# Transposing normalised tiles 4 to 16 by DMA instead of on TensorE, in a layer with Gaussian attention and a wide FFN

**Profile.** How to read it: one execution, slowest core, us unless ns; L and a number is a source line. 1 busy time by engine, 2 the same in 40 slices (tenths; PEclk the granted TensorE clock), 3 DMA queues, 4 the chain that set the end, 5 groups by cost and what they waited for, 6 DMA issues and landing times.

```text
span 605.1 us, 7565 instructions; the slowest of 8 cores (602.1 to 605.1 us)
## 1 busy us (share of the span) xinstructions
PE 581.1 (96%) x2896; PEld 273.4 (45%) x2896; DVE 171.1 (28%) x312; ACT 142.7 (24%) x238; POOL 52.1 (9%) x38
## 2 busy tenths in 40 slices
PE   0699999999999999999999999999999999999997
PEld 0345546554444444444444444444444444444443
DVE  3777605443202120303021221203030211213033
ACT  1357643110141213030312112030302122120300
POOL 2000109960000000000000000000000000000000
PEclk9999999999999999999999999999999999999999
DMA  7974447009960000710800044071000000112034
GB/s 163 249 217 140 63 78 129 12 2 157 151 109 1 0 1 0 119 21 2 140 0 1 0 64 76 1 106 34 1 0 1 0 1 1 74 67 104 36 128 151
DMA packets 19107, 39.33 MB, mean 65 GB/s; under 512 B 1408, under 2 KB 3456, under 8 KB 19072
## 3 DMA queue, kind: packets, MB, share of 16 engines
q0 software_dynamic: 11440, 20.97, 22.1%
q1 hardware_dynamic: 7200, 17.83, 8.5%
q10 hardware_dynamic: 432, 0.05, 0.1%
HBM read 51.43 MB, written 8.39 MB: 99 GB/s over the span
## 4 chain that ended last, share of the span: by engine, by line
PE 94%; DMA 4%; DVE 1%; issue 0%; DVEq 0%; ACT 0%; ACTq 0%; SPq 0%
PE pb L285 37%; PE pb L267 37%; PE pb L248 9%; PE pb L209 9%; DMA acc<-xp 4%; PE pb L230 2%; PE pb L197 1%; DVE xntm L339 0%; DVE st L320 0%; DVE acc L376 0%; DVEq L322 0%; DVE nw L331 0%; ACT vt L396 0%; DVE rs L335 0%; DVE nw L333 0%
## 5 line engine op out<-in xcount | busy, mean ns | idle before, releaser
L267 PE MATMUL pb<-xn,w1p 128*128 128x512 bf16 x1024 | 223.5, 379 | 0.0
L285 PE MATMUL pb<-w2p,hid 128*128 128x512 bf16 x1024 | 223.5, 379 | 0.0
L376 DVE TENSOR_TENSOR acc<-pb,acc 128x512 f32<-128x512 f32 x128 | 88.5, 692 | 353.5 <-PE pb L285 353.5
L436 ACT ACTIVATE hid<-pb,b_sb 128x512 bf16<-128x512 f32 x128 | 87.9, 687 | 354.8 <-PE pb L267 354.8
L267 PEld LDWEIGHTS pb<-xn,w1p 128*128 128x128 bf16 x1024 | 100.3, 98 | 120.7
L285 PEld LDWEIGHTS pb<-w2p,hid 128*128 128x128 bf16 x1024 | 100.1, 98 | 120.9
L209 PE MATMUL pb<-win_sb,xn 128*128 128x512 bf16 x272 | 63.3, 387 | 0.0
L248 PE MATMUL pb<-wout_sb,att 128*128 128x512 bf16 x256 | 55.7, 379 | 0.0
L209 PEld LDWEIGHTS pb<-win_sb,xn 128*128 128x128 bf16 x272 | 26.4, 100 | 29.4 <-issue 2.0
L248 PEld LDWEIGHTS pb<-wout_sb,att 128*128 128x128 bf16 x256 | 25.0, 98 | 29.5
L176 POOL TENSOR_TENSOR acc<-acc,b_sb 128x1024 f32<-128x1024 f32 x16 | 37.0, 2345 | 0.0
(11 more groups left out here) (26 smaller groups left out, 64.5 us busy)
## 6 DMA issues: line engine op xcount, KB each, us to landing
acc<-xp SPq DMA_DIRECT2D x16, 512.0 KB, 5.4
w1p<-w POOLq DMA_DIRECT2D x4, 2048.0 KB, 17.0
w2p<-w POOLq DMA_DIRECT2D x4, 2048.0 KB, 16.6
out<-acc SPq DMA_DIRECT2D x32, 256.0 KB, 2.1
win_sb<-wint POOLq DMA_DIRECT2D x2, 1024.0 KB, 23.0
wout_sb<-woutt POOLq DMA_DIRECT2D x1, 2048.0 KB, 17.0
xh<-xp SPq DMA_DIRECT2D x1, 512.0 KB, 5.3
b_sb<-b2t SPq DMA_DIRECT2D x1, 512.0 KB, 6.2
```

What stands on the lines that cost most here:

```text
L267: mm = pe.matmul(pb[4 + g1 % 4][:, :], w1p[p % 2][:, col:col + 128], xn[:, dc * TOK + c * 512:dc * TOK + (c + 1) * 512], start=(dc == 0), ...
L285: mm = pe.matmul(pb[g2 % 4][:, :], hid[i % 2][:, b * 512 + tt * 128:b * 512 + (tt + 1) * 128], w2p[p % 2][:, b * 1024 + gq * 512:b * 1024 ...
L376: v.tensor_tensor(dst, pb[g2 % 4][:, :], dst, op=ALU.add).then_inc(s_fin, 1)
L436: sc.activation(hid[i % 2][:, b * 512:(b + 1) * 512], pb[4 + g1 % 4][:, :], AF.Relu, bias=b1_sb[:, blk:blk + 1]).then_inc(s_relu, 1)
```

**Starting point.**

| | us |
|---|---|
| time before, median of 3 (lowest to highest) | 606.79 (606.65 to 606.86) |
| the profiled execution | 606.71 |
| its span, slowest core | 605.1 |
| TensorE busy (matmul) | 581.1, 96% of the span |
| VectorE busy | 171.1, 28% |
| ScalarE busy | 142.7, 24% |
| GpSimd busy | 52.1, 9% |
| of TensorE: 1024 + 1024 matmuls of the FFN | 223.5 + 223.5 |
| of TensorE: 272 matmuls of the values | 63.3 |
| of TensorE: 136 transpositions | 11.6 |

**Computes.**

```python
def reference(x, input_weights, output_weight, w1, b1, w2, b2):    # x: 4 x 4096 x 1024
    xn = (x - mean(x)) / sqrt(var(x) + 1e-5)                       # over the last axis
    v = xn @ input_weights.T                                       # 8 heads of 128
    attended = einsum('hqk,bhkd->bhqd', gaussian_probs, v)         # fixed probs, no softmax
    attn = attended @ output_weight.T
    ffn = relu(xn @ w1 + b1) @ w2 + b2                             # width 4096
    return x + attn + ffn
```

**Change tried.** The tiles 0 to 3 keep the old way. Each of the tiles 4 to 16 is transposed by one DMA on the SP queue, from `xntm` in SBUF into `xn` in SBUF, with a semaphore of its own. The DMA of tile t-3 is issued behind the load of tile t, and those of the last three tiles behind all loads. TensorE's values wait for that semaphore, VectorE waits for it before it overwrites a buffer of the ring, and the thirteen groups of transpositions on TensorE and copies on ScalarE are gone. ScalarE computes the roots at the same places as before.

```diff
--- before.py
+++ after.py
@@ -42,6 +42,8 @@
 PW = WID // NPIECE
 PB = PW // 128
 
+
+XT = 4
 VORDER = [(t, gq) for gq in range(2) for t in range(4)] + [(t, gq) for t in range(4, NT) for gq in range(2)]
 
 
@@ -108,6 +110,7 @@
     s_iota, s_g, s_pexp, s_prob = sem("s_iota"), sem("s_g"), sem("s_pexp"), sem("s_prob")
     s_var, s_r0, s_xn = sem("s_var"), sem("s_r0"), sem("s_xn")
     s_xt, s_xfm = sem("s_xt"), sem("s_xfm")
+    s_xd = [sem(f"s_xd{i}") for i in range(XT, NT)]
     s_vmm, s_vev = sem("s_vmm"), sem("s_vev")
     s_amm, s_ata, s_atd = sem("s_amm"), sem("s_ata"), sem("s_atd")
     s_omm, s_xb, s_y = sem("s_omm"), sem("s_xb"), sem("s_y")
@@ -118,10 +121,20 @@
 
         @block.sync
         def _(sync):
+            def transpose_out(t):
+                sync.wait_ge(s_xn, t + 1)
+                sync.dma_start_transpose(
+                    xn.rearrange("p (c n) -> p c n", c=8)[:, :, t * 128:(t + 1) * 128],
+                    xntm[t % 4][:, :]).then_inc(s_xd[t - XT], 16)
+
             for t in range(NT):
                 if t >= 2:
                     sync.wait_ge(s_x[t - 2], 16)
                 sync.dma_start(xin(t)[:, :], xp[t * 128:(t + 1) * 128, :]).then_inc(s_x[t], 16)
+                if t >= XT + 3:
+                    transpose_out(t - 3)
+            for t in range(NT - 3, NT):
+                transpose_out(t)
             sync.dma_start(b2_sb[:, :], b2t[:, :]).then_inc(s_b2, 16)
 
             for og in range(32):
@@ -200,7 +213,10 @@
 
             def values(i):
                 t, gq = VORDER[i]
-                pe.wait_ge(s_xfm, t + 1)
+                if t < XT:
+                    pe.wait_ge(s_xfm, t + 1)
+                else:
+                    pe.wait_ge(s_xd[t - XT], 16)
                 if t == 0:
                     pe.wait_ge(s_win[gq], 16)
                 if i >= 4:
@@ -217,7 +233,6 @@
                 pe.wait_ge(s_vev, 2 * (4 * c + 5))
                 if c == 0:
                     pe.wait_ge(s_prob, 4)
-                    pe.wait_ge(s_xfm, NT)
                 for h in range(NH):
                     a = 8 * c + h
                     k, r = h % 4, REACH[h % 4]
@@ -292,10 +307,7 @@
             transposes(0)
             done = 0
             for i, (t, gq) in enumerate(VORDER):
-                if gq == 0 and t + 1 < 4 or i in (5, 7):
-                    done += 1
-                    transposes(done)
-                elif t >= 4 and gq == 0 and t + 2 < NT:
+                if gq == 0 and t + 1 < XT:
                     done += 1
                     transposes(done)
                 values(i)
@@ -334,8 +346,10 @@
                 v.drain()
                 v.tensor_mul(r, r, q)
                 v.drain()
-                if t >= 4:
+                if 4 <= t < XT + 4:
                     v.wait_ge(s_xt, t - 3)
+                elif t >= XT + 4:
+                    v.wait_ge(s_xd[t - 4 - XT], 16)
                 v.tensor_scalar(xntm[t % 4][:, :], xin(t)[:, :], mv[:, 2 * t:2 * t + 1], r,
                                 op0=ALU.subtract, op1=ALU.mult).then_inc(s_xn, 1)
 
@@ -418,11 +432,12 @@
             rstd(1)
             done = 0
             for i, (t, gq) in enumerate(VORDER):
-                if gq == 0 and t + 1 < 4 or i in (5, 7) or t >= 4 and gq == 0 and t + 2 < NT:
+                if gq == 0 and t + 1 < XT or i in (5, 7) or t >= 4 and gq == 0 and t + 2 < NT:
                     done += 1
                     if done + 1 < NT:
                         rstd(done + 1)
-                    xn_out(done)
+                    if done < XT:
+                        xn_out(done)
                 value_out(i)
                 if 12 <= i < 20 and i % 2 == 0:
                     kernel_row((i - 12) // 2)
```

**Forecast.** The prediction took TensorE to bound the kernel nearly everywhere (busy 96% of the span, 94% of the chain of waits). It summed 606.8 - 5.7 (transpositions) + 0.4 (first wait) = 601.5 us, range 600 to 640.

**After the run.** New time over old: 1.0154, so slower.

With the change the kernel takes 616.41 us (614.79 to 617.09), the kernel before 606.72 us in the same comparison: a ratio of 1.0154, 95% interval 1.0141 to 1.0167. It is slower by 9.7 us.

What follows compares the result with a forecast made beforehand.

Steps and rivals of the forecast that it cites:

- What TensorE saves: Value stage: thirteen groups of eight transpositions leave TensorE, 13 x 0.44 = 5.7 us, all on the path.
- The duration of a transposing DMA: SP queue, value stage: a 256 KB transposition goes like a 512 KB x load, landing in 5.4 us, and fits.
- the 8.5 us that it has: Value stage: three tiles, 10.4 us, less about 2 us for reciprocal root and normalisation; only 5 to 6 for tiles 5 and 6.
- The short first wait: A short first wait for a transposing transfer in the value stage, put at 0.4 us and added to the time.
- The strongest way to the slower side: x-load queue: transpositions at casting-load pace, 5.75 us per 256 KB; period 3.90 to 5.75, 24 us lost, 631 us; chance 0.4.
- The estimate of 10.5 us a tile: Value stage: eight 128x128 DMA transpositions at 1309 ns one after another, time near 690 us; no chance of its own.
- the overlap: Value stage: the transfer hides behind three tiles' work, with DMA shares 0.69 at 30 to 40 us, 0.63 at 40 to 50.
- the range of 600 to 640 us: Whole kernel time, around 601.5 us; chances 0.5 faster, 0.08 within 0.2%, 0.42 slower.

**Why the prediction was wrong.**

**The main cause.** The change made the kernel 9.7 us slower (616.41 against 606.72 us) because the transposing DMAs of the last tiles, from tile 12 or 13 on, meet the 2 MB casting load of the output weights, which GpSimd issues at about 61 us. Each transposition is 1,056 packets of about 256 bytes, 66 on each DMA engine. Beside the load every one of them (31 ns) alternates with a packet of the load (195 ns): from 68 to 75 us the counts are 531 and 532. That makes 66 x 226 ns = 14.9 us by estimate; some 4 us pass before the first of them moves. So 256 KB that land in 3.9 us before that load take 17.8 us beside it, TensorE stops for 13.1 us on the slowest core, and its clock falls to 1.2 GHz, which costs 2.7 us more. With that load cut to an eighth and as many matmuls as before the kernel took 602.60 us, 0.64% faster than before (ratio 0.9921 to 0.9951).

**What TensorE saves: right.** The prediction took 0.44 us for a tile's eight transpositions and 13 x 0.44 = 5.7 us in all. With the change a tile takes 3.46 us where it took 3.90.

**The duration of a transposing DMA: right away from that load.** It was to go like a load of x, 5.4 us, within the 8.5 us that it has. Up to 60 us it landed in 3.9 us. The short first wait, put at 0.4 us, was 1.3 us on the slowest core, ahead of tile 6, and absent on the seven others. The strongest way to the slower side, a queue that is slow at every tile so that the period rises to 5.75 us and the time to 631 us, didn't come: the period was 3.46 us for six tiles in a row. Its price was misread, too: the two casting loads of 1024 KB were in flight together and both had landed some 28 us after the first was issued, so 256 KB at their pace are 3.5 us and not 5.75. The estimate of 10.5 us a tile didn't come true either, which the prediction drew from the 1309 ns for 128x128 in the Trainium skill, "VectorE: DVE Perf Modes", The three transpose paths: eight blocks in one DMA took 3.9 us to landing here. The trace comes closer to the Trainium skill, "Advanced Engine Details and Errata", X-Bar Transpose (TRN2), by which such DMAs are as fast as regular ones: in the same part of the kernel a plain copy in 256-byte pieces landed in 3.2 us, though one in 2 KB rows took only 2.3 us.

**The step that failed: the overlap, what else is on the DMA engines at the end of the stage.** The prediction let the transfer fit behind the work of three tiles. It priced the new transfers against the traffic of 30 to 50 us and took the end of the stage for the same. But the last five transpositions are issued at 62 to 90 us, and the trace of before shows another load there:

```profile
65.79 0.93 POOL L156 DMA_DIRECT2D wout_sb<-woutt  x1
91.35 0.87 POOL L160 DMA_DIRECT2D w1p<-w  x1 [24.62 <-PE pb L209]
```

In the kernel before, this load had the engines for itself: the last load of x was issued at 48.4 us, nothing in the values needed a DMA after that, and the weights are not used until the projection. In the stretch of 70 to 80 us the DMA engines were full (a share of 1.06) at no cost. The change put thirteen transfers on TensorE's path, and the last of them into the stretch of that load, which now begins at 61.6 us. The forecast of 601.5 us lacked this term: on core 3, the slowest, the 13.1 us stop and 2.7 us of low clock, with the first wait 17.1 us. That the range of 600 to 640 us held the time is luck: it was that wide for a queue that is slow at every tile, which didn't come.

**That it is packets.** Three runs tell it apart from the other readings. With a plain copy in the same 256-byte pieces instead of the transposition the kernel still took 612.84 us, and the copies 13.0 us beside the load, so it isn't the crossing of rows and columns. With a plain copy of the same 256 KB in 2 KB rows it took 603.88 us, and the copies 7.1 us (2.3 us away from the load), so it isn't mainly the bytes. With all loads of x moved ahead of the late transpositions it took 617.59 us, so it isn't the late load of tile 16 in the same queue. The Trainium skill, "DMA: Bandwidth & Descriptors", Queues, rings and completion order, states that each DMA engine goes round robin between its queues at packet granularity. The trace agrees: 532 packets of the weights and 531 of the SP queue in the same 7 us, though the former carry 1.09 MB and the latter 0.14 MB.

**Why it can't simply be moved.** With the load of the weights held back until all transpositions had landed, the values ended at 81.0 to 86.5 us (87.7 to 90.6 before), but the time was 608.26 us, ratio 1.0013 to 1.0035: the load takes 18.8 us, came after TensorE wanted it, and cost a stop of 4.9 us and a stretch at a clock of 0.72 on the slowest core. With tiles 4 to 12 alone by DMA, tiles 13 to 16 on TensorE, and the load behind tile 12, the kernel took 604.09 us, ratio 0.9942 to 0.9984. That is the gain without the meeting: 2.8 us. The full 9 x 0.44 = 4.0 us are missed by about a new wait of TensorE for a normalised tile, 1.5 us on the slowest core and 0.5 to 1.0 us on the others.

**The rest of the gain.** With the load cut to an eighth the full change gave 4.2 us of the 5.7, though the end of the values came 6.4 us sooner in the median of the cores (83.2 against 89.6 us). The metric is the slowest core, and the cores lie further apart with the change, 595.1 to 601.0 us against 602.1 to 605.1. They do so when the values end, at 80.6 to 86.6 us (87.7 to 90.6 before); behind that point the slowest core needs some 514.5 us in both kernels. On the slowest core the sum is 5.7 us of transpositions and 0.9 us of a stop at 41 us less, 2.2 us in three waits for transposing DMAs and 0.1 us of a later start more: 4.3 us, and its values ended 4.1 us sooner.

**What stays open.** The transposition that meets the load begins to move data only about 4 us after its issue, and even copies in 2 KB rows land in 7.1 us beside the load and not in 2.3: no run here shows why. Nor is it shown what makes the three waits on that one core.

**What to carry to other kernels.**

A transfer that is moved onto the critical path must be laid beside all the traffic of the stretch in which it will run, tile by tile to the last one, and a load that costs nothing where it stands can become the most expensive one there. Count packets and not only bytes: a transfer in 256-byte pieces that shares the DMA engines with a large load takes about its number of packets per engine times the sum of both packet times (14.9 us of 17.8 here). Work put off to make room has a time at which it is needed, and a long stop of TensorE costs the wait and then the low clock (13.1 and 2.7 us here).

**What the runs showed of the hardware that was not expected.**

A transposing DMA from SBUF to SBUF of 128 x 1024 in bf16 holds the SP queue's issue for 1.22 us and lands in 3.9 us in the median. It is 1,056 packets, and beside a casting load these alternated one for one with its 2 KB packets (531 against 532 in 7 us); such a meeting stretched the landing to 17.8 us. Away from that load a plain copy in 256-byte pieces lands in 3.2 us and one in 2 KB rows in 2.3 us. A casting load of only 256 KB, beside the transpositions, took 9.3 us to land, more than half of the 18.2 us of one of 2 MB. And where that load was held back and the projection had to wait for it, the waits of 1.8 to 3.0 us left the mean clock at 0.999 or more, and those of 4.3 to 5.2 us came with one of 0.994 to 0.997, on the slowest core with 0.72 in the 6 us that followed.
